# A graph network's mean pass: the edge product as two 64-row matmuls into two PSUM banks, and the segment sums one step later

## The chip, the cores and the metric

One NeuronCore of a Trainium2 chip runs the whole program in one launch. The metric is device time in microseconds (us); the kernel before took 6831.78 us, the median of three runs (6830.96 to 6833.45). Its profile comes from one more execution.

## The reference: what is computed

The input is a graph of N = 6250 nodes with 64 features each and E = 206250 directed edges sorted by destination. Two residual blocks follow each other. The first, which the change touches, is a mean over edges; the second is three layers of attention over the same edges, two heads in the first two and one in the third:

```
h = relu(layernorm(x))
msg = relu(concat(h[dst], edge_attr_16) @ W1 + b1)     # one row of 64 for each edge
aggr = segment_sum(msg, dst) / max(count(dst), 1)
x = x + relu(aggr + h @ Wres + bres)
h = relu(layernorm(x))
x = x + three attention layers over (h, edge_attr_32, src, dst)
```

Since h[dst] @ W1[0:64] + b1 is the same for all edges of one destination, the kernel computes it once for each node (the table PT) and only expands it to the edges; edge_attr_16 @ W1[64:80] is computed for each edge.

## The kernel before, in words

The program runs in phases: setup, a node phase that writes PT, the mean pass over all edges, a node phase that folds its sums, and then three attention passes over all edges with node phases between. The edges are cut into 202 blocks of 1024, each 8 columns (T = 8) of 128 edges. A block can span more than one window of W = 42 destinations, and then it is taken once for each window; a step is one block in one window. Five engines run through the steps with their own instruction streams, joined by semaphores, and buffers of three slots (step number modulo 3) carry the data.

A step s of the mean pass does this:

- SP (SyncE's queue) reads the block's number and the window's base from a table (`place_of`), issues the load of `ea` (the edge attributes, transposed, 128 partitions of 8 columns x 16 features; line 1525) once TensorE has used that slot (`e` of step s-3), and then the load of `qw` (the 42 rows of PT, split into three bf16 parts; line 1544) once `q` of step s-3 is done.
- ScalarE issues the load of `db` (destination numbers, line 1532), POOL that of `sdn` (the same by partitions, line 1518).
- VectorE builds the one-hot matrices `O` (line 722, edges by window columns) and `OT` (line 733, its transpose, into `OTs`), two steps ahead of the sums.
- TensorE computes the edge product `e` (line 897): the stationary operand is `ea` (128x128), the moving one `bd16`, a block-diagonal matrix that holds W1[64:80] eight times, once for each column of edges; 128 rows by 512 columns into one PSUM bank `pE[u]`. Eight bf16 matmuls `q` (line 921) add the expanded rows of PT to it.
- ScalarE applies the relu (line 1002) into `vals`.
- TensorE sums the messages by destination, `agg` (line 963): eight f32 matmuls, `vals` stationary, `O` moving, into a bank which takes turns among pG, pQ and pY.
- VectorE adds the sums to the node accumulator `acc` (line 890).

The order on each engine is written out by hand in `vector_step` and `tensor_step`. With the step counter at t, TensorE issues `e` of step t+1, then `agg` of step t, then `q` of step t+1; VectorE issues `acc` of step t-1, then `O` and `OT` of step t+2. SP, ScalarE and POOL each have a loop of three steps, with the first steps ahead of it. The semaphore values that a wait names are computed from the place of an operation in these orders.

The attention passes use the same PSUM tiles pE, pY, pQ and pS under the same names.

Of the kernel before, what the change touches and what calls it, by code (L numbers as in the profile page):

```python
# [11 lines left out]
ACT = mybir.ActivationFunctionType  # L12
# [4 lines left out]
T = 8  # L17
# [43 lines left out]
def gnn_program(nc, z, a):  # L61
    ctx = ExitStack()
    with ctx:
        build(nc, z, a, ctx)


def build(nc, z, a, ctx):
    B, NCOL, NT, SM = z.blocks, z.nc, z.tiles, z.smax
    N = z.n

    def sb(name, shape, dt=F32):
        return ctx.enter_context(nc.sbuf_tensor(name, shape, dt))

    def pb(name, shape, dt=F32):
        return ctx.enter_context(nc.psum_tensor(name, shape, dt))
# [8 lines left out]
    acc = sb("acc", [66, NCOL])  # L84
    SQ = sb("SQ", [128, NT, 64])
    st = sb("st", [128, 4, NT])
    bd16 = sb("bd16", [128, T * 64])
# [37 lines left out]
    ea = [sb(f"ea{u}", [128, 256]) for u in range(3)]  # L125
    dr = [sb(f"dr{u}", [16, 128], I32) for u in range(3)]
    qw = [sb(f"qw{u}", [128, 64], BF16) for u in range(3)]
# [3 lines left out]
    OTs = [sb(f"OTs{u}", [128, T, 128], BF16) for u in range(3)]  # L131
    kj = sb("kj", [128, T, 64])
    vj = [sb(f"vj{u}", [128, T, 64]) for u in range(3)]
    vals = [sb(f"vals{u}", [128, T, 66]) for u in range(3)]
# [16 lines left out]
    fb = [sb(f"fb{u}", [W, 66]) for u in range(3)]  # L151
    dd = sb("dd", [128, T, 2])

    pE = [pb(f"pE{u}", [128, T * 64]) for u in range(3)]
    pY = pb("pY", [128, 512])
    pQ = pb("pQ", [128, 512])
    pS = pb("pS", [128, 512])
    pG = pb("pG", [128, 512])
    pM = pb("pM", [128, 512])
    pAT = pS[0:16, 0:128]  # L160
# [495 lines left out]
    def edge_pass(name, kind, l, heads, qtab, kvtab, eat):  # L656
# [5 lines left out]
        H, C = heads, 64 // heads  # L662
        scale = 1.0 / float(np.sqrt(np.float32(C)))
        att = kind == "att"
        AR = 64 + H
        if att:
            order = {
                "V": ["A kj", "A vj", "B fhi", "B fm", "B flo", "B cr", "Z OT", "A prod", "A alpha", "C d1", "C d",
                      "Z cont", "Z last", "A flag", "A O", "B X", "B Mhi", "B Mm", "B Mlo", "B df", "C vals",
                      "D facc", "D acc", "A scan"],  # L670
                "P": ["B Fb", "A q", "D agg7", "B Mn", "Z e", "A aT", "B Me"],
                "A": ["A tb", "C w", "C wide", "A lb", "A Ob", "B fb", "B fbw"],
            }
        else:
            order = {
                "V": ["C acc", "Z O", "Z OT"],
                "P": ["A e", "B agg7", "A q"],
                "A": ["A relu"],
            }
        FULL = "ZABCD" if att else "ZABC"  # L680
# [9 lines left out]
        pos = {k: {o[2:]: n for n, o in enumerate(order[k])} for k in order}  # L690
        K = {k: len(order[k]) for k in order}
        NL = 6 if att else 1
        sums = [pG, pG, pG] if att else [pG, pQ, pY]
        columns = pIo if att else iof[:, 0:W]

        def val(k, o, s):

            t4 = s + (BIAS - lead[stage[k][o]])
            return t4.times(3 * K[k], 0) + (t4.c % 3) * K[k] + pos[k][o] + 1

        def after(e, k, o, s):
            e.wait_ge(prog[k], val(k, o, s))  # L702

        def opening(s):

            return isinstance(s.i, int) and s.c <= 1

        def hold(e):

            e.sem_inc(spare, 1)  # L710

        def ge16(e, sems, per, s):
            e.wait_ge(sems[s.slot], s.times(16 * per, 16 * per))
# [178 lines left out]
        def p_e0(e, s):  # L892
            u = s.slot
            ge16(e, s_e, 1, s)
            if att:
                return e.matmul(pE[u][:, 0:256], ea[u][:, 0:128], bd32[:, l, :], start=True, stop=True)  # L896
            return e.matmul(pE[u][:, :], ea[u][:, 0:128], bd16[:, :], start=True, stop=False)

        def p_e1(e, s):
            u = s.slot  # L900
            return e.matmul(pE[u][:, 256:512], ea[u][:, 128:256], bd32[:, l, :], start=True, stop=True)  # L901
# [8 lines left out]
        def p_q(e, s, j):  # L910
            u = s.slot
            if j == 0 and att and opening(s):
                after(e, "V", "OT", s)
                hold(e)
            if j == 0 and not att:
                after(e, "V", "OT", s)
                hold(e)
                ge16(e, s_l, NL, s)
                hold(e)
            out = pQ if att else pE[u]  # L920
            return e.matmul(out[:, 64 * j:64 * j + 64], OTs[u][:, j, :], qw[u][:, :],  # L921
                            start=att, stop=att or j == T - 1)

        def p_aT(e, s):
            u = s.slot
# [4 lines left out]
        def p_Fb(e, s):  # L930
            after(e, "V", "scan", s)
            hold(e)
            return e.transpose(pFb[:, 0:H * T], Fs[0:H * T, :], ident[0:H * T, 0:H * T])  # L933

        def p_Mc(e, s):
            return e.matmul(pMn[:, 0:(T + 1) * 3 * H], onb[0:1, :], cb[0:1, H - 1, 0:(T + 1) * 3 * H],
                            start=True, stop=False)

        def p_Mn(e, s, j):
            u = s.slot  # L940
            if j == 0:
                after(e, "A", "Ob", s)
                hold(e)
                after(e, "V", "cr", s)
                hold(e)
            lhs = cmb[:, :] if j == T else Ob[u][:, j, :]
            rhs = cr[:, 0:3 * H] if j == T else fw[u][:, j, 0:3 * H]
            return e.matmul(pmn[:, j, :], lhs, rhs, start=False, stop=j == T)  # L948
# [9 lines left out]
        def p_agg(e, s, j, out=None):  # L958
            u = s.slot
            if j == 0 and not att:  # L960
                after(e, "A", "relu", s)
            out = sums[u] if out is None else out
            return e.matmul(out[0:AR, 0:W], vals[u][:, j, 0:AR], O[u][:, j, :], start=j == 0, stop=j == T - 1)  # L963

        def p_fac(e, s, fac=pFac):
            return e.matmul(fac[0:AR, :], fb[s.slot][:, 0:AR], e0[0:W, :], start=True, stop=True)
# [32 lines left out]
        def a_relu(e, s):  # L999
            u = s.slot  # L1000
            after(e, "P", "q", s)
            return e.activation(vals[u][:, :, 0:64], pE[u][:, :].rearrange("p (j c) -> p j c", c=64), ACT.Relu)  # L1002

        dV, dP, dA = (sem(f"{name}_drain_{k}") for k in "VPA") if att else (None, None, None)
        nV = place(["fhi1", "fm1", "flo1", "cr1", "d1_2", "d_2", "flag0", "vals2", "facc3", "acc3",
# [232 lines left out]
        def missing(e, k, t, first, last):  # L1238
            t4 = t + BIAS
            n, m = pos[k][first], pos[k][last] + 1  # L1240
            e.wait_ge(prog[k], t4.times(3 * K[k], 0) + t4.c % 3 * K[k] + n)
            e.sem_inc(prog[k], m - n)  # L1242
# [80 lines left out]

        def tensor_step(e, t, on):
            pP = prog["P"]
            zt, at, bt, dt = t + 2, t + 1, t, t - 2
            if not att:
                if "A" in on:
                    p_e0(e, at).then_inc(pP, 1)
                else:  # L1330
                    missing(e, "P", t, "e", "e")
                if "B" in on:
                    for j in range(T - 1):
                        p_agg(e, bt, j)
                    p_agg(e, bt, T - 1).then_inc(pP, 1)
                else:
                    missing(e, "P", t, "agg7", "agg7")
                if "A" in on:
                    for j in range(T - 1):
                        p_q(e, at, j)  # L1340
                    p_q(e, at, T - 1).then_inc(pP, 1)
                else:
                    missing(e, "P", t, "q", "q")
                return
            if "B" in on:
                p_Fb(e, bt).then_inc(pP, 1)
            else:
                missing(e, "P", t, "Fb", "Fb")
            if "A" in on:
                for j in range(T - 1):  # L1350
                    p_q(e, at, j)
                p_q(e, at, T - 1).then_inc(pP, 1)
            else:
                missing(e, "P", t, "q", "q")
            if "D" in on:
                after(e, "V", "acc", dt - 1)
                hold(e)
                p_fac(e, dt)
                for j in range(T - 1):
                    p_agg(e, dt, j)  # L1360
                p_agg(e, dt, T - 1).then_inc(pP, 1)
            else:
                missing(e, "P", t, "agg7", "agg7")
            if "B" in on:
                p_Mc(e, bt)
                for j in range(T):
                    p_Mn(e, bt, j)
                p_Mn(e, bt, T).then_inc(pP, 1)
            else:
                missing(e, "P", t, "Mn", "Mn")  # L1370
            if "Z" in on:
                p_e0(e, zt)
                p_e1(e, zt).then_inc(pP, 1)
            else:
                missing(e, "P", t, "e", "e")
            if "A" in on:
                p_aT(e, at).then_inc(pP, 1)
            else:
                missing(e, "P", t, "aT", "aT")
            if "B" in on:  # L1380
                for j in range(T - 1):
                    p_Me(e, bt, j)
                p_Me(e, bt, T - 1).then_inc(pP, 1)
            else:
                missing(e, "P", t, "Me", "Me")
# [392 lines left out]
```

## Time and profile before

| what | value |
|---|---|
| median of three runs | 6831.78 us |
| profiled execution, its own time | 6821.33 us |
| span of the profile | 6819.5 us |
| busy share: PE (matmul), DVE, ACT, POOL | 65%, 64%, 16%, 69% |
| mean granted TensorE clock, share of 2.4 GHz | 0.537 |
| mean pass: first `e` to last `acc` | 72.95 to 530.20 us |

The span is what the trace covers; the execution's own time lies 1.8 us above it. PE is TensorE's matmul work and PEld its weight loads, which run beside it; DVE is VectorE, ACT ScalarE, POOL GpSimd; a name with a q (SPq, ACTq, PEq) is that engine's instruction queue. Matmuls are pipelined and the ends of their records are modelled, so that two records can overlap by a few tenths of a microsecond; start to start is the better measure. An f32 matmul leaves two records.

### The profile page before, as it was taken

The page shows a single profiled execution, that of the slowest core. Times are in us where ns is not written, and L with a number is a line of the kernel's source. Part 1 is how long each engine was busy: PE and PEld are TensorE (multiplying, and loading weights), DVE is VectorE, ACT ScalarE, POOL GpSimd, SP SyncE. Part 2 cuts the span into 40 slices and gives each one's busy share as a digit, 9 for nine tenths or more (in the row PEclk, how much of TensorE's full clock was granted, in tenths as well). Part 3 has the DMA queues.
Part 4 walks back from the last instruction along what each step waited for, and adds up shares of the span by engine and source line. Part 5 has one row for each costly group of instructions (what it writes and reads, how often), then busy time and mean ns, then how long its engine had stood idle before and what let it go on. Part 6 is the DMA issues. An engine that isn't in the chain of part 4 may idle for free. (4 is left out here: it accounts for less than half of the span.)

```text
span 6819.5 us, 149747 instructions
## 1 busy us (share of the span) xinstructions
PE 4426.5 (65%) x36620; PEld 3476.9 (51%) x36620; DVE 4364.2 (64%) x15732; ACT 1118.8 (16%) x4722; POOL 4728.0 (69%) x5116
## 2 busy tenths in 40 slices
PE   7996666666666667666666666667666666666665
PEld 5775444444444446444444444446444444444444
DVE  5556666666666666666666666666666666666666
ACT  3222111111111112111111111112111111111111
POOL 1224777777777775777777777775777777777776
PEclk8995555555555555555555555555555555555555
DMA  4553333333333333333333333333333333333333
GB/s 127 159 159 97 95 96 95 95 95 95 95 95 95 95 96 99 95 96 96 95 95 95 96 95 95 95 95 96 96 95 95 95 95 95 95 95 96 95 95 80
DMA packets 687682, 675.79 MB, mean 99 GB/s; under 512 B 369234, under 2 KB 506388, under 8 KB 687636
## 3 DMA queue, kind: packets, MB, share of 16 engines
q0 software_dynamic: 161600, 320.52, 19.1%
q1 hardware_dynamic: 496944, 301.76, 16.5%
q10 hardware_dynamic: 29092, 52.97, 2.6%
q8 instruction: 19, 0.31, 0.0%
q14 instruction: 27, 0.22, 0.0%
HBM read 652.96 MB, written 21.67 MB: 99 GB/s over the span
## 5 line engine op out<-in xcount | busy, mean ns | idle before, releaser
L1621 POOL DMA_INDIRECT Gall<-KV,sdn x4848 | 4591.5, 947 | 1516.9 <-issue 1375.2
L754 DVE TENSOR_TENSOR kj<-Gall,pE 128x512 f32<-128x512 f32 x603 | 414.3, 687 | 1977.2 <-DMA Gall<-KV,sdn 1975.1
L963 PE MATMUL pG<-O,vals 128*66 128x42 f32 (+1 forms) x10736 | 1291.9, 308 | 0.7 <-ACTq L1242 0.7
L963 PEld LDWEIGHTS pG<-O,vals 128*66 128x66 f32 (+1 forms) x10736 | 1200.8, 223 | 47.3 <-ACT vals L1002 26.9
L948 PE MATMUL pY<-fw,Ob 128*42 128x6 bf16 (+1 forms) x4800 | 255.4, 176 | 1141.8 <-DVE cr L807 1141.8
L994 ACT ACTIVATE vals<-dd 128x16 f32<-128x16 f32 (+1 forms) x606 | 131.6, 217 | 4680.7 <-DVE dd L834 4672.2
L948 PEld LDWEIGHTS pY<-fw,Ob 128*42 128x42 bf16 x4800 | 220.7, 121 | 1196.1 <-issue 1196.0
L896 PE MATMUL pE<-bd,ea 128*128 128x256 f32 x1212 | 739.7, 714 | 13.6 <-PEq L1242 13.6
L955 PEld LDWEIGHTS pM<-Mb,OTs 42*128 42x128 bf16 x4800 | 176.6, 101 | 919.9 <-issue 919.9
L901 PE MATMUL pE<-bd,ea 128*128 128x256 f32 x1212 | 642.4, 633 | 0.0
L955 PE MATMUL pM<-Mb,OTs 42*128 42x6 bf16 (+1 forms) x4800 | 210.3, 163 | 512.9 <-DVE df L825 510.5
L933 PE MATMUL pS<-ident,Fs 16*128 16x16 f32 (+1 forms) x600 | 150.0, 250 | 599.3 <-DVE Fs L784 580.4
L901 PEld LDWEIGHTS pE<-bd,ea 128*128 128x128 f32 x1212 | 407.5, 336 | 109.2
L933 PEld LDWEIGHTS pS<-ident,Fs 16*128 16x128 f32 (+1 forms) x600 | 106.5, 177 | 633.7 <-issue 633.7
L770 DVE TENSOR_REDUCE al<-kj 128x16 f32<-128x512 f32 (+1 forms) x603 | 414.3, 687 | 20.8
L733 DVE TENSOR_SCALAR OTs<-db,bfp 128x1024 bf16<-128x1024 int16 x808 | 406.9, 504 | 21.0 <-DMA dr<-in_dr 17.8
L759 DVE TENSOR_TENSOR vj<-Gall,pE 128x512 f32<-128x512 f32 x606 | 411.7, 679 | 0.0
L765 DVE TENSOR_TENSOR kj<-kj,pQ 128x512 f32<-128x512 f32 x603 | 407.8, 676 | 0.0
L842 DVE TENSOR_TENSOR vals<-vj,pE 128x512 f32<-128x512 f32 x597 | 401.5, 672 | 0.0
L1518 POOL DMA_DIRECT2D sdn<-in_sdn x202 | 108.8, 539 | 407.1 <-DVE OTs L733 331.7
L921 PE MATMUL pQ<-qw,OTs 128*128 128x64 bf16 x4848 | 367.4, 240 | 8.2 <-DVEq L1242 5.4
L722 DVE SCALAR_TENSOR_TENSOR O<-sdn,bf,pM 128x336 f32<-128x336 int32 x603 | 329.2, 546 | 0.0
(223 smaller groups left out, 6540.7 us busy)
## 6 DMA issues: line engine op xcount, KB each, us to landing
db<-D SPq DMA_DIRECT2D x606, 256.0 KB
ea<-in_ea SPq DMA_DIRECT2D x606, 128.0 KB
Gall<-KV,sdn POOLq DMA_INDIRECT x4848
db<-D ACTq DMA_DIRECT2D x202, 256.0 KB, 3.6
qw<-QT SPq DMA_DIRECT2D x1818, 5.2 KB
dr<-in_dr SPq DMA_DIRECT2D x1212, 4.0 KB
ea<-in_ea SPq DMA_DIRECT2D x202, 64.0 KB, 3.5
sdn<-in_sdn SPq DMA_DIRECT2D x606, 12.0 KB
```

The source lines that it names most:

```text
L733: return e.tensor_scalar(OTs[u][:, :, :].rearrange("p j m -> p (j m)"), db[u][:, :], bfp[:, bass.ds(s.value(), 1)], None, ALU.is_equal)
L754: return e.tensor_tensor(kj[:, :, :], G[u][:, :, 0:64], pE[u][:, :].rearrange("p (j c) -> p j c", c=64), ALU.add)
L759: return e.tensor_tensor(vj[u][:, :, :], G[u][:, :, 64:128], pE[u][:, :].rearrange("p (j c) -> p j c", c=64), ALU.add)
L765: return e.tensor_tensor(kj[:, :, :], kj[:, :, :], pQ[:, :].rearrange("p (j c) -> p j c", c=64), ALU.mult)
L770: return e.tensor_reduce(al[u][:, 0:H * T].rearrange("p (h j) -> p j h", h=H), kj[:, :, :].rearrange("p j (h c) -> p j h c", h=H), AX.X, A ...
L842: return e.tensor_tensor(vals[u][:, :, 0:64].rearrange("p j (h c) -> p j h c", h=H), vj[u][:, :, :].rearrange("p j (h c) -> p j h c", h=H) ...
L896: return e.matmul(pE[u][:, 0:256], ea[u][:, 0:128], bd32[:, l, :], start=True, stop=True)
L901: return e.matmul(pE[u][:, 256:512], ea[u][:, 128:256], bd32[:, l, :], start=True, stop=True)
L948: return e.matmul(pmn[:, j, :], lhs, rhs, start=False, stop=j == T)
L955: return e.matmul(pme[:, j, :], OTs[u][0:W, j, :], Mb[:, 0:3 * H], start=True, stop=True)
L963: return e.matmul(out[0:AR, 0:W], vals[u][:, j, 0:AR], O[u][:, j, :], start=j == 0, stop=j == T - 1)
L1621: e.indirect_dma_start(G[u][:, j, :], None, kvtab, bass.IndirectOffsetOnAxis(ap=sdn[u][:, j:j + 1], axis=0)).then_inc(s_g[u], 16)
```

## The change

The change touches the mean pass alone in what is executed; for the attention passes only the names of the PSUM tiles are formed differently.

1. Six PSUM banks become three pairs of 1024 columns. The old names are views of them: `pE[0]` and `pE[1]` are the two halves of pair 0, `pE[2]` and `pY` those of pair 1, `pQ` and `pS` those of pair 2.
2. In the mean pass step s uses pair u = s modulo 3, the first 256 columns of either bank. `e` becomes two f32 matmuls: partitions 0 to 63 of `ea` and `bd16` with columns 0 to 255 into the first bank, partitions 64 to 127 with columns 256 to 511 into the second. The off-diagonal quarters of `bd16`, which hold zeros, are no longer streamed. `q` adds columns 0 to 3 into the first bank and 4 to 7 into the second; the relu reads both.
3. TensorE's order at counter t becomes `agg` of step t-1, `e` of step t+1, `q` of step t+1. All sums go into the one bank pG, and `agg` of step s waits for `acc` of step s-1 as well as for the relu of step s.

```diff
-    pE = [pb(f"pE{u}", [128, T * 64]) for u in range(3)]
-    pY = pb("pY", [128, 512])
-    pQ = pb("pQ", [128, 512])
-    pS = pb("pS", [128, 512])
+    pair = [pb(f"pair{u}", [128, 1024]) for u in range(3)]
+    pE = [pair[0][:, 0:512], pair[0][:, 512:1024], pair[1][:, 0:512]]
+    pY, pQ, pS = pair[1][:, 512:1024], pair[2][:, 0:512], pair[2][:, 512:1024]
...
-                "P": ["A e", "B agg7", "A q"],
+                "P": ["C agg7", "A e", "A q"],
...
-        sums = [pG, pG, pG] if att else [pG, pQ, pY]
+        sums = [pG, pG, pG] if att else [pG, pG, pG]
...
-            return e.matmul(pE[u][:, :], ea[u][:, 0:128], bd16[:, :], start=True, stop=False)
+            for h in range(2):
+                p = e.matmul(pair[u][:, 512 * h:512 * h + 256], ea[u][64 * h:64 * h + 64, 0:128],
+                             bd16[64 * h:64 * h + 64, 256 * h:256 * h + 256], start=True, stop=False)
+            return p
...
-            out = pQ if att else pE[u]
-            return e.matmul(out[:, 64 * j:64 * j + 64], OTs[u][:, j, :], qw[u][:, :],
-                            start=att, stop=att or j == T - 1)
+            if att:
+                out = pQ[:, 64 * j:64 * j + 64]
+            else:
+                out = pair[u][:, 64 * j + 256 * (j // 4):64 * j + 256 * (j // 4) + 64]
+            return e.matmul(out, OTs[u][:, j, :], qw[u][:, :], start=att, stop=att or j % 4 == 3)
...
                 after(e, "A", "relu", s)
+                hold(e)
+                after(e, "V", "acc", s - 1)
+                hold(e)
...
-            return e.activation(vals[u][:, :, 0:64], pE[u][:, :].rearrange("p (j c) -> p j c", c=64), ACT.Relu)
+            return e.activation(vals[u][:, :, 0:64].rearrange("p (h j) c -> p h j c", h=2),
+                                pair[u][:, :].rearrange("p (h b j c) -> p h b j c", h=2, b=2, c=64)[:, :, 0, :, :],
+                                ACT.Relu)
...
-            zt, at, bt, dt = t + 2, t + 1, t, t - 2
+            zt, at, bt, ct, dt = t + 2, t + 1, t, t - 1, t - 2
             if not att:
+                if "C" in on:
+                    for j in range(T - 1):
+                        p_agg(e, ct, j)
+                    p_agg(e, ct, T - 1).then_inc(pP, 1)
+                else:
+                    missing(e, "P", t, "agg7", "agg7")
                 if "A" in on:
                     p_e0(e, at).then_inc(pP, 1)
                 else:
                     missing(e, "P", t, "e", "e")
-                if "B" in on:
-                    for j in range(T - 1):
-                        p_agg(e, bt, j)
-                    p_agg(e, bt, T - 1).then_inc(pP, 1)
-                else:
-                    missing(e, "P", t, "agg7", "agg7")
```

`hold` is a semaphore increment that nobody waits for; it keeps each wait on an instruction of its own.

## Rows read from the trace of the kernel before

**Rows 1.** Windows view: busy us (instructions) by engine, granted clock, DMA share, GB/s.

```profile
300.00:400.00 100.00, 97.87 (x1170) 70.66 (x1168) 50.82 (x134) 26.37 (x44) 24.07 (x45) 1.00 0.59 159
```

**Rows 2.** Source view of line 1525, 82 to 523 us: SP's issues of ea.

```profile
L1525 SPq DMA_DIRECT2D ea<-in_ea  x197: 361/364/367, 83.0 to 521.6; - x197
...
DMA to landing us min/median/max: 1.8/3.6/4.7
```

**Rows 3.** Timeline of SP: start us, duration, engine, line, operation, count.

```profile
302.48 0.36 SPq L1525 DMA_DIRECT2D ea<-in_ea  x1
303.18 0.36 SPq L1544 DMA_DIRECT2D qw<-PT  x1
304.63 0.36 SPq L1525 DMA_DIRECT2D ea<-in_ea  x1
...
306.78 0.36 SPq L1525 DMA_DIRECT2D ea<-in_ea  x1
...
309.19 0.36 SPq L1525 DMA_DIRECT2D ea<-in_ea  x1
```

**Rows 4.** Timeline of one step; in brackets the idle time before and its releaser.

```profile
303.59 0.41 PE L921 MATMUL pE<-qw,OTs 128*128 128x64 bf16 x8
...
303.83 1.10 PE L897 MATMUL pE<-bd,ea 128*128 128x512 f32 x2
...
304.03 0.60 ACT L1002 ACTIVATE vals<-pE 128x512 f32<-128x512 f32 x1 [1.50 <-PE pE L921]
...
304.77 1.09 PE L963 MATMUL pY<-O,vals 128*65 128x42 f32 x16
...
305.69 0.41 PE L921 MATMUL pE<-qw,OTs 128*128 128x64 bf16 x8
...
306.09 1.13 PE L897 MATMUL pE<-bd,ea 128*128 128x512 f32 x2
```

**Rows 5.** Waits, 100 to 520 us: who waited for whom, total us, times, longest.

```profile
PEld pY L963 <- ACT vals L1002: 31.0, 62, 0.6
...
PEld pE L897 <- DMA ea<-in_ea: 16.5, 55, 0.8
```

**Rows 6.** Source view of line 897, 100 to 520 us: two weight loads a step.

```profile
L897 PEld LDWEIGHTS pE<-bd,ea x376: 186/189/192, 100.1 to 518.7; 128*128 128x128 f32 x188
```

**Rows 7.** Timeline of the first steps of the mean pass.

```profile
77.05 2.05 PE L897 MATMUL pE<-bd,ea 128*128 128x512 f32 x2
...
77.47 0.36 SPq L1544 DMA_DIRECT2D qw<-PT  x1
...
78.89 1.93 PE L963 MATMUL pG<-O,vals 128*65 128x42 f32 x16
...
79.33 0.37 SPq L1525 DMA_DIRECT2D ea<-in_ea  x1
...
80.62 0.61 PE L921 MATMUL pE<-qw,OTs 128*128 128x64 bf16 x8
...
82.95 0.36 SPq L1525 DMA_DIRECT2D ea<-in_ea  x1
```

**Rows 8.** Timeline of the last steps of the mean pass.

```profile
521.61 0.36 SPq L1525 DMA_DIRECT2D ea<-in_ea  x1
...
527.63 0.41 PE L921 MATMUL pE<-qw,OTs 128*128 128x64 bf16 x8
...
528.72 1.14 PE L963 MATMUL pG<-O,vals 128*65 128x42 f32 x16 [0.69 <-ACTq L1242]
...
530.00 0.20 DVE L890 TENSOR_TENSOR acc<-acc,pG 65x42 f32 x1 [1.87 <-PEq L1242]
```

**Rows 9.** Windows view of the pass's first steps and of the node phase behind it.

```profile
80.00:84.00 4.00, 4.00 (x44) 2.86 (x43) 1.79 (x6) 1.20 (x2) 0.53 (x1) 0.87 0.43 104
...
586.00:590.00 4.00, 3.21 (x28) 2.94 (x27) 0.00 (x0) 2.29 (x6) 0.00 (x0) 0.96 0.86 240
590.00:594.00 4.00, 4.00 (x21) 4.00 (x21) 2.75 (x7) 2.44 (x8) 1.88 (x2) 0.50 0.40 102
```

## The prediction

> **What bounds the kernel now.** I read the windows first. In the mean pass PE is busy 97.87 of 100 us, at a granted clock of 1.00, which is 2.4 GHz; DVE has 50.82 us, ACT 26.37 [rows 1]. That looks like a pass bound by TensorE, and the change makes TensorE's step shorter. So the question is whether TensorE sets the pace or only looks busy.
>
> The waits say that it doesn't always: PE's weight loads for `e` waited 55 times for the transfer of `ea` [rows 5]. So the next view is the queue that issues `ea`. SP's issues come at intervals of 2.15, 2.15 and 2.41 us (issues at 302.48, 304.63, 306.78 and 309.19) [rows 3]. This pattern of three repeats with hardly any change over the pass: 197 issues from 83.0 to 521.6 us [rows 2], a mean of 438.6 / 196 = 2.238 us. The third interval, 0.25 us longer, is the turn of SP's three-step loop. TensorE's `e` has 188 steps between 100.1 and 518.7 us [rows 6], 418.6 / 187 = 2.238 us: the same mean, but where nothing holds it, it steps in 306.09 - 303.83 = 2.26 or, from `q` to `q`, 305.69 - 303.59 = 2.10 us [rows 4]. An engine that is pulled by another would show the other's jitter; SP shows none. So SP's own instruction stream (table reads, register work, two issues of 0.36 us) sets the pace of the mean pass, and TensorE, which can do a step in 2.10 us, runs up to it and waits for `ea`.
>
> SP's own waits are not what costs the time there. The load of `ea` for step s waits for `e` of step s-3, and an `ea` lands 3.6 us (median) after its issue [rows 2]; add `e` at 1.1 us [rows 4] and the slot is free 4.7 us after its issue, against three periods = 6.7 us.
>
> **The change part by part.**
>
> *The edge product.* Before, `e` keeps PE for 304.77 - 303.83 = 0.94 us, start of `e` to start of `agg` [rows 4]. After, each half streams 256 columns in place of 512, with the same two records for an f32 matmul. If the halves run side by side, half of the 0.94, some 0.47 us, goes away. If they run one behind the other without overlap, the streaming is the same, and each may pay its own tail: the record lasts 1.10 us and the next matmul starts 0.94 after its start, so about 0.16 us of tail; 0.94 + 2 x 0.16 = 1.26 us. So `e` lies between 0.47 and 1.26 us; no row shows a 64-row f32 matmul, and I take 0.5, since all bounds here but the worst have the same effect. The Trainium skill says in "TensorE: Matmul & The Clock Gate", Part 3, that matmuls in different row groups run at the same time; by it `e` would be near the lower end and the sum the one given below. It also says, in "TensorEngine Tiling (Array Packing)", Key Properties, that a change of tiling mode drains TensorE; here there would be two such changes a step, and if they are dear the time is that of rival A. No row before decides between them.
>
> *The sums one step later.* Before, PE's load for `agg` waited for the relu 62 times at 0.5 us for one of the three banks alone [rows 5]; much of that time the array had `e` in it. After, the relu of step t-1 has a whole `e`, `q` and step change behind it, so this wait goes. What is late next is `ea` again. TensorE's step becomes `agg` 0.92 (305.69 - 304.77) + `q` 0.24 to 0.40 (303.83 - 303.59, 306.09 - 305.69) + `e` 0.5 = 1.66 to 1.82 us [rows 4]. SP's 2.24 us stays, so TensorE gains 0.28 us or more of free time a step (against 2.10), and all of it becomes waiting for `ea`. In the steady state the pass gains nothing: 197 steps x 0.
>
> *The waits added.* `agg` of s now waits for `acc` of s-1, as the sums share pG. VectorE's `acc` comes first in its step, directly behind the `agg` it needs, and VectorE has 50.82 / 45 = 1.13 us of work in a step of 2.24 [rows 1]; behind the waiting `agg` stand `e` and `q`, but the `acc` in question is a step old. `OT` of step t+2 comes behind `acc` of step t-1, so about 1.3 us behind the end of an `agg`, and its `q` stands a step later: some 2 us of room. Cost 0. What covers all of them is TensorE's free time: its step would have to grow by 0.42 us (2.24 - 1.82) before any of it shows, and each 0.1 us beyond that would cost 20 us over the pass. ScalarE's relu keeps its 512 elements at 0.60 us and issues one load; it has 2.24 us. `q` now follows `e` directly and can wait for `qw`, issued 0.70 us after `ea` [rows 3]; if it lands as late as `ea` does, `q` ends about 3.6 + 0.7 + 0.4 = 4.7 us after the issue of `ea`, and SP needs it 0.7 + 6.7 us after: not binding. SP's stream, ACT's and POOL's loads and their order are unedited.
>
> *The start.* SP's first steps do wait for TensorE, which then runs at 1.2 GHz: `ea` issues at 79.33 and 82.95, 3.62 us apart [rows 7]. The cause is that `q` of step 1 (80.62) stands behind `agg` of step 0 (78.89). After, that `agg` comes behind it: `e` from 77.05 for 2.05 us as before or half of it, 1.02, then `q` at once. The `qw` issue that follows is then limited by SP: 77.47 + 1.46 (303.18 to 304.63) + 0.25 + 0.70 = 79.9, and the next `ea` comes at about 81.3 if SP alone decides. It also waits for `e` of step 2: `q` of step 1 ends at 78.7 to 79.7 (0.61), `agg` of step 0 takes 1.73 (80.62 - 78.89), and that `e` 1.02, so it ends between 81.4 and 82.5. So SP starts its regular stream 0.4 to 1.6 us earlier; I take 1.2.
>
> *The end.* The last `ea` is issued at 521.61, its `q` runs at 527.63 and the last `acc` ends at 530.20 [rows 8]. After, it is issued at 520.4 and lands at 524.0 to 525.1 (3.6 to 4.7); `e` 0.5, then `q`, no earlier than `qw` (0.7 behind `ea`): 524.7 to 525.8, that is 1.8 to 2.9 us earlier. From `q` to the last `agg` it was 1.09 us; now the `agg` of the step before (0.92) lies in between beside the relu, start to start about 0.41 + 0.95 = 1.36, so 0.27 us is lost. The pass ends 1.5 to 2.6 us earlier; I take 2.2, the start's 1.2 included.
>
> *The other 93%.* The mean pass is 457 us of the 6819.5 us span. The attention passes execute the same instructions on the same banks; they only begin 2.2 us earlier.
>
> **Sum.** The profiled execution took 6821.33 us, 10.45 us below the median of the runs; by the sum it would take 6819.1 us. The runs, 6831.78 - 2.2: 6829.6 us, or -0.03%. About 0.2% (13.7 us) is what a measurement of this kernel can tell from no change, so this is no change.
>
> **The rivals.**
>
> *A, TensorE becomes slow enough to set the pace.* Place: the pair of 64-row matmuls. Its step would be 0.92 + 0.40 + 1.26 = 2.58 us, 0.34 above SP's: 0.34 x 197 = +67 us, 6899 us. It decides from `e` above 2.24 - 1.32 = 0.92 us. For it: no row shows the form, and today's `e` (0.94) stands at that point already. Against it: the halves touch different partitions and banks. The Trainium skill's "TensorEngine Tiling (Array Packing)", cited above, speaks for it. Chance 5%.
>
> *B, the clock falls.* TensorE idles some 0.4 to 0.6 us in each step after the change, where today it is busy almost without a gap at 1.00. In the node phase behind the pass, the clock went from 0.96 (586 to 590 us, PE busy 3.21 of 4 us) to 0.50, 1.2 GHz, and stayed there although PE was busy 4.00 of 4 us [rows 9]; so records that fill the time don't bring 2.4 GHz by themselves. At 1.2 GHz a step costs `agg` 1.73, `q` 0.61 and `e` 1.02 to 2.05 [rows 7] = 3.36 to 4.39 us, 1.12 to 2.15 above SP's. All steps: +221 us or more, 7050 us; 13 steps of 197 are enough to leave the 13.7 us. Against it: the work left is dense in each step, and in this same loop the clock rose from 0.50 as soon as `e`, `agg` and `q` followed each other (mean 0.87 from 80 to 84 us, [rows 9]); slow steps would pack the engine full again and so end themselves. "TensorE: Matmul & The Clock Gate", "A second HAM failure mode", in the Trainium skill, tells of a kernel whose clock swung because PE idled briefly between groups of matmuls; by it this would happen here. Chance 7%.
>
> *C, TensorE sets the pace after all* and SP's regular pattern is a consequence. Then a step falls from 2.24 to 1.82 us at most: 0.42 x 197 = -83 us, 6749 us. For it: 97.87 of 100 us busy [rows 1]. Against it: SP's intervals don't follow PE's. Chance 4%.
>
> **How the numbers follow.** No change (-1 to -4 us, 6828 to 6831) 84%, A 5%, B 7%, C 4%. Faster 4%, same 84%, slower 12%. The likeliest case alone, with the 10 us by which one execution already differed from the median, gives 6819 to 6841. Leaving out all of C and most of A and B leaves out under 2 in 10; toward the slower side, where more lies, I reach a little further, for a few slow steps of B: 6817 to 6848.
>
> **What would show it.** Right: SP's intervals for `ea` still 2.15, 2.15, 2.41; PE's busy share in the pass well below 97.87; waits of `e` for `ea` (16.5 us in 55 cases) several times as long and in nearly every step; no wait of `agg` for the relu or for `acc` worth naming; granted clock 1.00; the last `acc` 1.5 to 2.6 us earlier. Wrong: intervals of SP below 2.1 us (C), stretches at 0.50 between 81 and 530 us (B), `e` over 0.92 us start to start with no wait for `ea` (A).

## The result, and the profile after

The changed kernel took 7084.06 us (median of 8 runs, 7079.71 to 7085.54) against 6832.05 us for the kernel before (median of 8 runs beside it, 6830.07 to 6834.42): 252 us more, a ratio of 1.0368 with a 95% interval of 1.0357 to 1.0379. The forecast was no change.

First the windows view of the kernel after: stretch and its length, busy us (instructions) of PE, PEld, DVE, ACT and POOL, granted clock, DMA share, GB/s.

```profile
72.00:82.00 10.00, 6.61 (x48) 4.44 (x49) 4.03 (x9) 1.20 (x2) 1.61 (x3) 0.50 0.67 187
82.00:100.00 18.00, 18.00 (x152) 14.36 (x151) 5.75 (x16) 3.15 (x6) 2.99 (x6) 0.50 0.38 104
100.00:200.00 100.00, 100.00 (x805) 78.89 (x805) 33.02 (x87) 17.22 (x29) 15.26 (x29) 0.50 0.40 103
...
700.00:780.00 80.00, 78.00 (x636) 62.36 (x635) 24.22 (x66) 13.18 (x22) 9.67 (x18) 0.50 0.33 83
```

Against [rows 1], the clock is 0.50 (1.2 GHz) where it was 1.00 (2.4 GHz), from the pass's first step to its last. TensorE's records fill 100 of 100 us, so nothing starves it, and yet it completes 805 instructions in 100 us where the kernel before had 1170. The kernel before also entered this loop at 1.2 GHz and was at 2.4 within its first steps [rows 9]; here that rise never comes.

The timeline of one step of the kernel after (start us, duration, engine, line, operation, count, idle before and its releaser):

```profile
301.07 1.97 PE L970 MATMUL pG<-O,vals 128*65 128x42 f32 x16
...
302.97 1.22 PE L897 MATMUL pair<-bd,ea 64*128 64x256 f32 x4
...
304.12 0.61 PE L926 MATMUL pair<-qw,OTs 128*128 128x64 bf16 x8
...
304.54 1.97 PE L970 MATMUL pG<-O,vals 128*65 128x42 f32 x16
```

Start to start, `agg` (line 970 here) keeps TensorE for 302.97 - 301.07 = 1.90 us, `e` for 1.15 and `q` for 0.42: a step of 3.47 us, with no wait in it. Compare [rows 4], where `agg` took 0.92. SP's queue, which set the pace before, now follows (source view of the line that issues `ea`):

```profile
L1534 SPq DMA_DIRECT2D ea<-in_ea x197: 361/364/365, 82.1 to 762.9; - x197
...
DMA to landing us min/median/max: 1.7/1.8/2.1
```

That is 680.8 / 196 = 3.473 us between issues against 2.238 [rows 2]. The difference, 1.235 us, times 197 is 243 us. The pass as a whole runs from 72.88 us to the end of its last `acc`:

```profile
778.32 0.20 DVE L889 TENSOR_TENSOR acc<-acc,pG 65x42 f32 x1 [2.59 <-PEq L1251]
```

778.52 - 72.88 = 705.6 us, where it was 457.3 [rows 8]. So 248 us of the loss lie in the mean pass. The two profiles differ by 7078.8 - 6819.5 = 259 us; the other 11 us are about what the profiled execution of the kernel before lay below its median. TensorE's step is now the longest of the pass, and it is that long at 1.2 GHz alone, as the experiments show.

### The profile page after: what moved, and what is told of

The parts are those of the page before. It is cut to its first block and busy times, and to the rows that moved or that the text cites. A ratio compares the mean times of both kernels' runs of the same rounds, so it can differ in the third digit from the quotient of the medians.

```text
span 7078.8 us, 151024 instructions
## 1 busy us (share of the span) xinstructions
PE 4682.4 (66%) x37024; PEld 3708.7 (52%) x37024; DVE 4359.4 (62%) x15732; ACT 1118.6 (16%) x4722; POOL 4738.6 (67%) x5116
## 5 line engine op out<-in xcount | busy, mean ns | idle before, releaser
L753 DVE TENSOR_TENSOR kj<-Gall,pair 128x512 f32<-128x512 f32 x603 | 414.1, 687 | 1993.7 <-DMA Gall<-KV,sdn 1991.6
L970 PE MATMUL pG<-O,vals 128*65 128x42 f32 (+1 forms) x12880 | 1614.4, 316 | 0.8 <-DVEq L1251 0.8
L970 PEld LDWEIGHTS pG<-O,vals 128*65 128x65 f32 (+1 forms) x12880 | 1502.8, 232 | 10.2 <-issue 0.9
L952 PE MATMUL pair<-fw,Ob 128*42 128x6 bf16 (+1 forms) x4800 | 255.2, 176 | 1158.2 <-DVE cr L806 1158.2
L895 PE MATMUL pair<-bd,ea 128*128 128x256 f32 x1212 | 739.6, 714 | 13.5 <-PEq L1251 13.5
L903 PE MATMUL pair<-bd,ea 128*128 128x256 f32 x1212 | 642.5, 634 | 0.0
L926 PE MATMUL pair<-qw,OTs 128*128 128x64 bf16 x6464 | 490.5, 241 | 10.3 <-DVEq L1251 5.4
L903 PEld LDWEIGHTS pair<-bd,ea 128*128 128x128 f32 x1212 | 407.8, 336 | 108.9
L926 PEld LDWEIGHTS pair<-qw,OTs 128*128 128x128 bf16 x6464 | 363.5, 126 | 162.8 <-issue 142.8
L758 DVE TENSOR_TENSOR vj<-Gall,pair 128x512 f32<-128x512 f32 x606 | 411.6, 679 | 0.0
L764 DVE TENSOR_TENSOR kj<-kj,pair 128x512 f32<-128x512 f32 x603 | 407.9, 676 | 0.0
```

Of the source, the lines that this page charges most:

```text
L753: return e.tensor_tensor(kj[:, :, :], G[u][:, :, 0:64], pE[u][:, :].rearrange("p (j c) -> p j c", c=64), ALU.add)
L758: return e.tensor_tensor(vj[u][:, :, :], G[u][:, :, 64:128], pE[u][:, :].rearrange("p (j c) -> p j c", c=64), ALU.add)
L764: return e.tensor_tensor(kj[:, :, :], kj[:, :, :], pQ[:, :].rearrange("p (j c) -> p j c", c=64), ALU.mult)
L926: return e.matmul(out, OTs[u][:, j, :], qw[u][:, :], start=att, stop=att or j % 4 == 3)
```

## The experiments

Each time is compared with runs of the kernel before taken beside it, which is why that time differs from place to place. split_only, full_rows, pair_twice, warm_start and filler_ea_act ran once each. The first three are decided by some 260 us, where runs of the kernel before beside them span 6818.40 to 6823.37 us. An idle matmul is one whose result nobody reads; a TensorE that idles is one that waits.

### Which part of the change: order, banks, rows or streamed columns

**split_only** undoes the new order and keeps the pair (a diff against the kernel after):

```diff
-                "P": ["C agg7", "A e", "A q"],
+                "P": ["A e", "B agg7", "A q"],
...
-                        p_agg(e, ct, j)
+                        p_agg(e, bt, j)
```

with the block of `agg` moved behind that of `e` again.

> The changed kernel with the order of before: e (the pair of 64-row matmuls), agg of the same step, q; one sums bank. Theory T1 (the 64-row pair in place of the 128x512 product is what leaves the clock at 1.2 GHz): granted clock 0.50 through the whole mean pass, a step of agg 1.90 + e 1.15 + q 0.42 = 3.47 us, about 7084 us. Rival T2 (the later sums and the new order are what leave it there): clock 1.00, SP's pace of 2.24 us a step, about 6830 us.

Measured: 7083.02 us against 6820.65. Its windows view, 300 to 400 us:

```profile
300.00:400.00 100.00, 100.00 (x802) 78.64 (x800) 33.23 (x87) 17.38 (x29) 15.35 (x29) 0.50 0.41 101
```

The pair alone does the whole damage, at a clock of 0.50; T2 falls here already.

**order_only** keeps the order and undoes the pair:

```diff
-            for h in range(2):
-                p = e.matmul(pair[u][:, 512 * h:512 * h + 256], ea[u][64 * h:64 * h + 64, 0:128],
-                             bd16[64 * h:64 * h + 64, 256 * h:256 * h + 256], start=True, stop=False)
-            return p
+            return e.matmul(pE[u][:, :], ea[u][:, 0:128], bd16[:, :], start=True, stop=False)
```

with `q` and the relu on the one bank again.

> The changed kernel with the one 128x512 product into one bank, but its new order and its one sums bank. T1: clock 1.00 from the first steps on, steps of 2.24 us set by SP, 6828 to 6831 us, within 0.1% of the kernel before. T2: clock 0.50, a step of agg 1.90 + e 2.05 + q 0.42 = 4.37 us, 900 us for the pass, about 7270 us.

Measured: 6823.70 us against 6820.65, ratio 1.0004 (0.9995 to 1.0014). At SP's pace the order and the one sums bank cost nothing and bring nothing, as the prediction had it for the whole change.

**full_rows** keeps order, pair of banks and two matmuls, but gives either matmul all 128 rows:

```diff
-                p = e.matmul(pair[u][:, 512 * h:512 * h + 256], ea[u][64 * h:64 * h + 64, 0:128],
-                             bd16[64 * h:64 * h + 64, 256 * h:256 * h + 256], start=True, stop=False)
+                p = e.matmul(pair[u][:, 512 * h:512 * h + 256], ea[u][:, 0:128],
+                             bd16[:, 256 * h:256 * h + 256], start=True, stop=False)
```

> The changed kernel with e as two matmuls of 128 rows by 256 columns into the two banks: the same number of matmuls and banks, but all 128 rows in either, so that the streamed columns are those of before. T1, that the shorter streaming is to blame: clock 1.00, 2.24 us a step, about 6830 us. Rival T3, that two banks or two matmuls are to blame: clock 0.50, a step of 1.90 + 2.05 + 0.42 = 4.37 us, about 7270 us.

Measured: 6820.22 us against 6820.65. T3 falls: neither the banks nor the number of matmuls matters. This kernel streams the zero quarters of `bd16` again, over all 128 rows, and its two matmuls take as long as the one product did: 0.95 us start to start, `e` at 302.10 and `q` at 303.05.

**pair_twice** keeps the pair of 64-row matmuls and issues it twice, first into columns of the same banks that nobody reads:

```diff
-            for h in range(2):
-                p = e.matmul(pair[u][:, 512 * h:512 * h + 256], ea[u][64 * h:64 * h + 64, 0:128],
-                             bd16[64 * h:64 * h + 64, 256 * h:256 * h + 256], start=True, stop=False)
+            for k in (256, 0):
+                for h in range(2):
+                    p = e.matmul(pair[u][:, 512 * h + k:512 * h + k + 256], ea[u][64 * h:64 * h + 64, 0:128],
+                                 bd16[64 * h:64 * h + 64, 256 * h:256 * h + 256], start=True, stop=k > 0)
```

> The changed kernel with the pair of 64-row matmuls issued twice, the first time into unused columns of the same banks: the rows are split as in the change, the streamed columns are twice as many. If the shorter streaming is to blame (T1a): the clock rises to 1.00, e takes about 1.0 us of a step of 2.24, about 6830 us. If the split of the rows itself is to blame (T1b): clock 0.50, a step of 1.90 + 2.2 + 0.42 = 4.5 us, about 7290 us.

Measured: 6846.34 us against 6820.65. The windows and one step:

```profile
80.00:84.00 4.00, 4.00 (x31) 3.13 (x28) 1.07 (x3) 0.60 (x1) 0.27 (x1) 0.50 0.55 139
84.00:88.00 4.00, 4.00 (x60) 3.48 (x60) 1.16 (x3) 1.20 (x2) 0.80 (x2) 0.96 0.35 98
```

```profile
301.41 1.12 PE L971 MATMUL pG<-O,vals 128*65 128x42 f32 x16
...
302.46 1.14 PE L898 MATMUL pair<-bd,ea 64*128 64x256 f32 x8
...
303.53 0.41 PE L927 MATMUL pair<-qw,OTs 128*128 128x64 bf16 x8
...
303.77 1.12 PE L971 MATMUL pG<-O,vals 128*65 128x42 f32 x16
```

More work for TensorE, and 26 us over the kernel before instead of 252: the clock rises in the pass's first steps, as in the kernel before. `e` takes 303.53 - 302.46 = 1.07 us for two pairs, and the step 2.36 us, so TensorE and not SP paces it: (2.36 - 2.24) x 197 = 24 us, about the 26 it lost. The expected 6830 us had the step at SP's 2.24. T1a holds: splitting the rows by itself is harmless. The loop rises to 2.4 GHz with the pair twice and stays at 1.2 with the pair once; why the chip decides so, no run shows.

### Can the pair hold the faster clock, once it has it?

**warm_start** is the kernel after with eight idle matmuls ahead of the pass:

```diff
             n = count_of(e)
+            if not att:
+                for k in range(8):
+                    e.matmul(pG[:, :], ident[:, :], bd16[:, :], start=True, stop=True)
```

> The changed kernel with eight 128x512 f32 matmuls of no use ahead of the mean pass's first step (identity by bd16, into pG, which the first agg overwrites), so that the pass begins at 2.4 GHz. Theory T1 with memory (the pair can hold the clock but can't raise it): clock 1.00 through the pass, steps of 2.24 us set by SP, some 6 us of extra work at the start, about 6827 us. Theory T1 without memory (the pair's step can't hold it either): 1.00 in the first steps, then 0.50 for the rest, 3.47 us a step, about 7085 us.

Measured: 6979.01 us against 6829.35, between the two theories. Its windows:

```profile
100.00:200.00 100.00, 90.23 (x1249) 70.45 (x1249) 51.26 (x135) 26.42 (x45) 23.85 (x45) 1.00 0.58 158
...
256.00:260.00 4.00, 3.50 (x42) 2.74 (x43) 1.11 (x3) 0.97 (x2) 0.94 (x2) 0.76 0.48 132
260.00:300.00 40.00, 40.00 (x323) 31.91 (x324) 12.90 (x35) 6.81 (x12) 6.00 (x12) 0.50 0.39 105
```

So the same loop, begun at 2.4 GHz, kept it to some 258 us, about 180 us, at SP's pace (76 issues of `ea` from 83.0 to 251.4 us, 2.245 apart) and with PE busy 90.23 of 100 us; then it fell, and did not come back although PE was then busy 40.00 of 40. What stood just before the fall:

```profile
254.39 0.70 PE L897 MATMUL pair<-bd,ea 64*128 64x256 f32 x4
256.36 0.39 PE L926 MATMUL pair<-qw,OTs 128*128 128x64 bf16 x8 [1.27 <-DMA qw<-PT]
```

TensorE waited 1.27 us for `qw`, the longest of 23 such waits. The second longest came much earlier:

```profile
135.02 0.39 PE L926 MATMUL pair<-qw,OTs 128*128 128x64 bf16 x8 [1.09 <-DMA qw<-PT]
```

The clock stayed at 1.00 behind that one. So a wait of this size does not always fell it, and that the last one did is not shown: one fall in one run.

**warm_ea_act** takes SP out of the way as well, by giving the load of `ea` to ScalarE:

```diff
-                load_db(e, At(0, c), block_of(e, At(0, c)))
+                b = block_of(e, At(0, c))
+                load_db(e, At(0, c), b)
+                load_ea(e, At(0, c), b)
                 a_relu(e, At(0, c - 3)).then_inc(prog["A"], 1)
```

in the steps ahead of the loop and in the loop, and the call of `load_ea` in `sync_step` dropped for the mean pass.

> The kernel warm_start with the load of ea issued by ScalarE ahead of its relu in place of SP, so that SP does not pace the pass and TensorE's idle time between steps goes. If the clock holds: e 0.55 + agg 1.05 + q 0.24 = 1.84 us a step, 0.40 x 197 = 79 us less, about 6748 us. If the clock falls all the same: 3.47 us a step, about 7085 us. If SP did not set the pace, the step stays where warm_start has it.

Measured: 6763.31 and 6765.13 us in two runs, 6900.40 and 6913.66 in the other two, against 6829.35. The mean granted clock over the span was 0.535 in the shorter ones and 0.520 in the longer ones. The expectation had one outcome for all runs, 6748 us or 7085; runs near the first came, some 16 us above it, and runs between the two. **warm_ea_act2** is the same kernel again:

> The kernel warm_ea_act again, in more runs. If a chance stall decides when the clock falls: times from 6763 us (held to the end) to about 7000 us, no two of the fallen ones alike, since each falls at another step; in a profile of a held run 1.00 through the pass and steps of about 1.9 us. If something fixed in the program decides it: the times repeat.

Measured: five runs from 6773.42 to 6776.30 us, one of 6911.52, against 6830.88. The long one was profiled:

```profile
200.00:296.00 96.00, 96.00 (x1398) 76.95 (x1397) 57.26 (x150) 29.72 (x51) 26.12 (x49) 1.00 0.67 185
296.00:304.00 8.00, 6.44 (x81) 4.81 (x79) 3.42 (x9) 1.68 (x3) 2.32 (x5) 0.87 0.54 161
304.00:400.00 96.00, 96.00 (x775) 76.09 (x774) 31.36 (x83) 16.76 (x28) 14.83 (x28) 0.50 0.39 102
```

```profile
295.00 0.55 POOL L1534 DMA_DIRECT2D sdn<-in_sdn  x1 [4.01 <-DVE acc L889]
...
298.87 0.57 DVE L721 SCALAR_TENSOR_TENSOR O<-sdn,bf,iof 128x336 f32<-128x336 int32 x1 [2.05 <-DMA sdn<-in_sdn]
...
300.13 0.39 PE L926 MATMUL pair<-qw,OTs 128*128 128x64 bf16 x8 [1.09 <-DVE acc L889]
```

POOL pauses for 4.01 us before one issue of `sdn`, VectorE then waits 2.05 us for that block, and TensorE 1.09 us for VectorE. The clock falls there, from 1.00 to 0.50, and stays. In the profiled run of warm_ea_act, one of its long ones, the clock falls at the same place, 302 us, behind the same kind of wait (0.93 us). Of the two outcomes expected for warm_ea_act2 this is nearer to the second: the three long runs lie within some 13 us of each other, as a fixed place in the program gives. The pause is at a fixed place: it comes at the 114th issue of `sdn` in every profile of this case, also in that of the kernel before (4.19 us, at 323.70), whose clock stays at 1.00. So the shorter runs will have met it too, but none of them was profiled; why the clock survives in them, and whether the wait felled it in the others, stays open.

**warm_filler** adds two idle bf16 matmuls a step to warm_ea_act, shown here; **warm_half** adds only the first of the two:

```diff
+            for h in range(2):
+                e.matmul(pair[u][:, 512 * h + 256:512 * h + 512], idb[:, :],
+                         idb[:, :].unsqueeze(1).to_broadcast([128, 2, 128]), start=True, stop=True)
             for h in range(2):
                 p = e.matmul(pair[u][:, 512 * h:512 * h + 256], ea[u][64 * h:64 * h + 64, 0:128],
```

> The kernel warm_ea_act with two bf16 matmuls of no use (128 rows by 256 columns, into the unused halves of the two banks) ahead of each pair. If the more that TensorE streams in a step keeps the clock through a stall, or brings it back: clock 1.00 through the pass, a step of 1.9 to 2.1 us, 6780 to 6800 us in all runs. If it changes nothing: runs of two kinds as before, about 6775 us where the clock holds and up to 7080 where it falls, at 3.9 us a step.

> The kernel warm_ea_act with one idle bf16 matmul (128 rows by 256 columns) a step, half of warm_filler. If the clock holds in all runs: a step of 2.0 us, 6785 to 6800 us each time. If the stall near the middle still fells it in some: those runs at 6920 us or more.

Measured: warm_filler 6819.20 us (6807.14 to 6823.01, 10 runs) against 6830.88, ratio 0.9983 (0.9974 to 0.9993); warm_half 6789.50 us (6788.52 to 6792.99, 5 runs) against 6824.77, ratio 0.9950 (0.9936 to 0.9964). No run of either was long, 15 in all, against three of ten without the idle matmuls. warm_filler lies above the 6780 to 6800 us that were expected for a held clock, as its step takes 2.15 us. Idle work of 0.2 to 0.3 us a step goes with a steady clock. It need not be the work itself that keeps it. The same pause of POOL stands in the profile of warm_half, but TensorE waits behind it for 0.39 us only, its one wait between 84 and 480 us:

```profile
306.00 0.54 POOL L1536 DMA_DIRECT2D sdn<-in_sdn  x1 [4.13 <-DVE OTs L732]
...
311.31 1.11 PE L972 MATMUL pG<-O,vals 128*65 128x42 f32 x16 [0.39 <-DVE OTs L732]
```

In warm_filler TensorE waits for nobody in that stretch. No run tells the more work from the shorter wait.

**filler_ea_act** is warm_filler without the matmuls ahead of the pass:

> The kernel warm_filler without the eight matmuls ahead of the pass: the changed kernel with ea issued by ScalarE and the two idle bf16 matmuls (128 rows by 256 columns) a step, begun at 1.2 GHz. If the filler lets the loop raise the clock by itself: 1.00 soon after the start, 2.13 us a step, about 6810 us. If raising wants more than holding: 0.50 through the pass, a step of agg 1.90 + filler 0.5 + e 1.15 + q 0.42 = 4.0 us, about 7190 us.

Measured: 6811.38 us against 6824.77, with the rise inside the pass:

```profile
88.00:92.00 4.00, 4.00 (x32) 2.94 (x32) 1.20 (x4) 0.60 (x1) 0.53 (x1) 0.50 0.43 113
92.00:96.00 4.00, 4.00 (x35) 2.71 (x33) 1.25 (x5) 0.60 (x1) 0.53 (x1) 0.60 0.33 101
96.00:100.00 4.00, 4.00 (x62) 3.20 (x60) 1.89 (x7) 1.20 (x2) 1.07 (x2) 1.00 0.38 110
```

With the filler the loop raises its own clock. The kernel after, without it, does not; its `ea` is on SP's queue, but TensorE waits for nothing there.

### Did SP set the pace before?

**before_ea_act** is the kernel before with the load of `ea` issued by ScalarE, the same edit as above; **order_ea_act** is order_only with it.

> The kernel before with the load of ea issued by ScalarE in place of SP; nothing else. If SP's stream sets the pace of the mean pass (2.24 us): TensorE's chain of relu, agg and q takes over at 2.10 us, 0.14 x 197 = 27 us less, about 6793 us. If TensorE sets it (rival C of the prediction): no change, 6820 us.

> The kernel order_only (the one 128x512 product, the sums one step later) with the load of ea issued by ScalarE in place of SP. Clock 1.00. TensorE's step without a wait: agg 0.95 + e 0.94 + q 0.24 = 2.0 to 2.1 us, so 27 to 45 us less than before, 6776 to 6793 us. If SP does not set the pace: 6823 us, as order_only.

Measured against 6829.35: before_ea_act 6794.91 us, ratio 0.9951 (0.9937 to 0.9965); order_ea_act 6803.79 us, ratio 0.9962 (0.9948 to 0.9977). The step of before_ea_act, from line 897's source view:

```profile
L897 PE MATMUL pE<-bd,ea x362: 592/634/676, 100.6 to 478.9; 128*128 128x512 f32 x181
```

181 steps, 378 / 180 = 2.10 us, what the prediction read as TensorE's own chain. SP did set the pace. With SP relieved the later sums are worth nothing more: order_ea_act's median lies 9 us behind that of before_ea_act. TensorE's step there is its own work alone,

```profile
301.00 1.10 PE L896 MATMUL pair<-bd,ea 128*128 128x512 f32 x2
...
301.94 0.40 PE L920 MATMUL pair<-qw,OTs 128*128 128x64 bf16 x8
...
302.17 1.12 PE L965 MATMUL pG<-O,vals 128*65 128x42 f32 x16
...
303.12 1.10 PE L896 MATMUL pair<-bd,ea 128*128 128x512 f32 x2
```

0.94 + 0.23 + 0.95 = 2.12 us: the wait for the relu is gone, but the relu had run beside `e`, so little was there to win. The expectation of 27 to 45 us less was too high: it was 26, as the step did not come down to 2.0 us. before_ea_act beats both kernels of the change, the one before by 34 us; warm_half does as much with more parts.

## Why the prediction was wrong

**What bounds the kernel before: right.** SP's regular 2.15, 2.15, 2.41 us was its own; taking one load off it made the pass faster by 34 us where 27 were expected. Rival C is dead.

**The order, the sums, the added waits: right in cost, not in place.** Forecast at 0; order_only measured a ratio of 1.0004. The free time was to become waiting for `ea`, and `qw` was "not binding". In warm_start, where the pair's loop ran at 2.4 GHz and SP's pace, it was the other way round (waits, 80 to 258 us: who waited for whom, total us, times, longest):

```profile
PE pair L926 <- DMA qw<-PT: 11.0, 23, 1.3
...
PE pair L897 <- DMA ea<-in_ea: 1.4, 3, 0.6
```

At SP's pace these waits cost nothing.

**The cost of the pair: too small, and hidden.** At 2.4 GHz I took `e` at 0.5 us within 0.47 to 1.26, and `agg` at 0.92. A step of warm_ea_act2 before the fall, with no wait in it:

```profile
293.43 1.12 PE L970 MATMUL pG<-O,vals 128*65 128x42 f32 x16
...
294.48 0.70 PE L897 MATMUL pair<-bd,ea 64*128 64x256 f32 x4
...
295.12 0.41 PE L926 MATMUL pair<-qw,OTs 128*128 128x64 bf16 x8
...
295.36 1.12 PE L970 MATMUL pG<-O,vals 128*65 128x42 f32 x16
```

Start to start that is 1.05 for `agg`, 0.64 for `e`, 0.24 for `q`: a step of 1.93 us, above the 1.66 to 1.82 of the sum and still below SP's 2.24. At 1.2 GHz the pair's record lasts 1.22 us against 2.05 for the one product [rows 7], so the two halves do run side by side. The Trainium skill's "TensorE: Matmul & The Clock Gate", Part 3, says that matmuls in different row groups run at the same time. On that the trace agrees.

What the pair costs beyond its streaming can be estimated: in pair_twice the second pair adds 1.07 - 0.64 = 0.43 us, so 0.21 us of a lone pair is something else; and `agg` takes 1.05 us ahead of a pair and 0.95 ahead of the one product (order_ea_act). Together this is some 0.3 us a step. The Trainium skill's "TensorEngine Tiling (Array Packing)", Key Properties, says that a change of tiling mode drains TensorE. The 0.3 us fit two such drains a step, which no run isolates. Rival A is dead all the same: it wanted `e` above 0.92 us at 2.4 GHz.

**The step that failed** is in "the sums one step later": TensorE's step of 1.66 to 1.82 us took `agg` and `q` from rows at 2.4 GHz, and so "197 steps x 0" took the clock of the old loop for granted in the new one. At 1.2 GHz the step is 3.47 us, 1.235 above SP's, and the term is +243 us. With the clock at 2.4 GHz the term would have been 0, as the 1.93 us above show. Beside that the start's and the end's 2.2 us do not count.

**Rival B had the price, not the mechanism.** It gave a step of 3.36 to 4.39 us and 7050 us, and the measured step is 3.47; but at 7% it lay outside the range. That its lower end comes so near is partly luck: `agg` (1.73, measured 1.90) and `e` (1.02, measured 1.15) were too short and `q` (0.61, measured 0.42) too long. Its mechanism was idle time between SP-paced steps that lets the clock fall. In the changed kernel there is no such idle time and no fall: PE's records fill the whole pass and the clock never rises. And in warm_start, where there was such idle time, nearly 10 of 100 us, the clock stayed at 1.00 for some 180 us. Its argument against, that slow steps pack the engine full and so end themselves, is what the trace refutes most plainly: 18.00 of 18 us, 100.00 of 100, at 0.50. The row for that was there: the node phase behind the pass, busy 4.00 of 4 us at 0.50 [rows 9]. I read it as a warning against trusting busy time and then trusted busy time.

The Trainium skill's "TensorE: Matmul & The Clock Gate", "A second HAM failure mode", tells of a clock that swings with brief idle between groups of matmuls. Here it did not swing: in the changed kernel it stayed low with no idle. Only the profiled runs of warm_start, warm_ea_act and warm_ea_act2 show a fall, each behind waits of 0.9 to 1.3 us, and none shows a return within the pass.

**What I should have weighed.** The loop is entered at 1.2 GHz in the kernel before and after [rows 7]. The question was therefore not only whether the new step holds 2.4 GHz but whether it can reach it from 1.2. The two differ: begun at 2.4 GHz, the pair's loop held it for some 180 us in warm_start, and, to judge by their times, to the end in seven of ten runs of warm_ea_act and warm_ea_act2. No row of the kernel before shows a loop with half the edge product, so the answer could not be read from it.

## What to carry to other kernels

Shortening TensorE's work can cost the clock, and then the other matmuls of the loop slow down with it (here `agg` from 0.92 to 1.90 us): when TensorE isn't the bound anyway, ask what a cut gains before asking what it costs. A busy PE in the profile is no sign of 2.4 GHz; read the granted clock beside it, and check that a loop that starts at 1.2 GHz still rises when its matmuls are cut. Before cutting work on the busiest engine, look for the queue whose issues come at an even beat: moving one load from SP to ScalarE gave 34 us, more than any edit of the matmuls that kept its clock without help.

## What the runs showed of the hardware

- The granted clock depends on its own past. The loop of the changed kernel stays at 0.50 for its 700 us and, begun faster, stays at 1.00 for some 180 to 220 us (warm_start, warm_ea_act2) or, by the times of unprofiled runs, to its end.
- Work of no use can make a kernel faster: the pair twice, 6846.34 us, against the pair once, 7084.06; with two idle matmuls a step and `ea` on ScalarE, 6811.38.
- With steps of 3.47 us `ea` lands 1.8 us after its issue (median), against 3.6 with steps of 2.24 [rows 2], at 103 GB/s against 159: which suggests, and does not show, that it waits behind other transfers in the faster loop.
- POOL makes a pause of 4 to 5.6 us before the 114th issue of `sdn` in every profile of this case, whatever the clock and the time (295.00 us in warm_ea_act2, 323.70 in the kernel before, 456.69 in the kernel after); its cause stays open.
- A pair of 64-row f32 matmuls in different row groups took 0.64 us where the one product took 0.94, not half: some 0.3 us a step, the longer `agg` included, go with the change between matmuls of 128 and of 64 rows (an estimate from pair_twice, warm_ea_act2 and order_ea_act).
